# Releasing the first layer's expert scatters one by one

**Profile.** The page is one execution under the profiler, slowest core; times in us unless marked ns, Lnnn a source line. Parts: engine busy times, 40 slices in busy tenths (PEclk is TensorE's granted clock), DMA queues, the critical chain, the costliest instruction groups (busy, mean ns, idle before and its releaser), DMA issues.

```text
span 656.6 us, 18958 instructions
## 1 busy us (share of the span) xinstructions
PE 482.1 (73%) x6235; PEld 333.3 (51%) x6235; DVE 514.3 (78%) x2562; ACT 312.4 (48%) x602; POOL 335.6 (51%) x332
## 2 busy tenths in 40 slices
PE   2344699998469999999999987888722899996000
PEld 1334588886335555555555544555422688875000
DVE  6889788888679898989898977988547688888412
ACT  1011588886135555555555542444301688884000
POOL 2677775164465454545555022046777400377773
PEclk9999999999769999999999997788855899998555
DMA  9951466564917171727262525001111555575422
GB/s 265 362 157 50 121 194 175 157 166 121 298 51 252 50 245 60 232 71 225 74 218 74 193 66 193 1 28 47 53 49 56 143 142 144 158 194 142 126 74 64
DMA packets 107230, 90.21 MB, mean 137 GB/s; under 512 B 11025, under 2 KB 99474, under 8 KB 106770
## 3 DMA queue, kind: packets, MB, share of 16 engines
q1 hardware_dynamic: 72850, 59.86, 29.5%
q0 software_dynamic: 8192, 16.79, 9.0%
q10 hardware_dynamic: 26112, 12.59, 6.6%
HBM read 47.25 MB, written 41.94 MB: 136 GB/s over the span
## 4 chain that ended last, share of the span: by engine, by line
PE 45%; DVE 26%; issue 10%; POOL 9%; ACT 4%; DMA 4%; SPq 1%; DVEq 1%; ACTq 0%; POOLq 0%
PE banks L1524 12%; DVE by_token L795 7%; POOL by_token L486 5%; PE banks L1535 5%; PE banks L1512 4%; POOL rows_by_expert L541 3%; PE banks L1458 3%; PE banks L1314 3%; PE banks L1290 2%; PE banks L1264 2%; PE banks L1450 2%; PE banks L1239 2%; DVE by_token L919 2%; PE banks L1255 1%; PE banks L1292 1%
## 5 line engine op out<-in xcount | busy, mean ns | idle before, releaser
L795 DVE CUSTOM_DVE_ANT_0 by_token<-banks,konst_sb 128x128 f32<-128x128 f32 (+1 forms) x512 | 147.1, 353 | 11.8 <-PE banks L1214 10.9
L541 POOL DMA_INDIRECT rows_by_expert<-by_token,posi x120 | 118.5, 988 | 56.8 <-issue 35.4
L628 ACT ACTIVATE pT<-banks 128x1536 f32<-128x1536 f32 x64 | 92.8, 1450 | 49.2 <-PE banks L1292 49.2
L1524 PE MATMUL banks<-xT,pT 128*64 128x128 f32 x1536 | 107.9, 284 | 3.1 <-DVE gT L1132 2.7
L729 ACT ACTIVATE pT<-w_experts 128x384 f32 x192 | 90.0, 516 | 22.7 <-DMA tab<-tabc 6.8
L486 POOL DMA_INDIRECT yg<-results_by_tile,tilepos x64 | 61.7, 964 | 76.1 <-PE banks L1292 32.7
L486 POOL DMA_INDIRECT by_token<-results_by_tile,tilepos x64 | 61.2, 957 | 69.0 <-DMA results_by_tile<-ysb 49.8
L1524 PEld LDWEIGHTS banks<-xT,pT 128*64 128x64 f32 x1536 | 84.5, 140 | 20.0 <-issue 19.5
L1535 PE MATMUL banks<-pT,gT 128*64 128x128 f32 x768 | 59.0, 275 | 3.0 <-DVE ysb L1146 3.0
L1146 DVE TENSOR_TENSOR ysb<-banks,w_experts 128x128 f32<-128x128 f32 x192 | 46.6, 283 | 15.4 <-issue 10.6
L622 ACT ACTIVATE mT<-banks 128x256 bf16<-128x256 f32 x64 | 24.5, 383 | 70.8 <-PE banks L1239 70.8
(11 more groups left out here) (159 smaller groups left out, 1020.1 us busy)
## 6 DMA issues: line engine op xcount, KB each, us to landing
xt<-rows_by_expert SPq DMA_DIRECT2D x192, 64.0 KB
results_by_tile<-ysb ACTq DMA_DIRECT2D x96, 128.0 KB
q_stack<-q_by_part SPq DMA_DIRECT2D x8, 1024.0 KB, 7.0
k_stack<-k_by_part SPq DMA_DIRECT2D x8, 1024.0 KB, 7.0
q_by_part<-q_parts SPq DMA_DIRECT2D x16, 384.0 KB, 3.0
k_by_part<-k_parts SPq DMA_DIRECT2D x16, 384.0 KB
x_resident<-in_x SPq DMA_DIRECT2D x8, 256.0 KB, 5.6
w_experts<-in_w_gu SPq DMA_DIRECT2D x1, 2048.0 KB, 10.7
```

Source lines behind the costliest of these rows:

```text
L541: pool.indirect_dma_start(out=rows_dram, out_offset=bass.IndirectOffsetOnAxis(ap=posi[:, c:c + 1], axis=0), in_=rows_of(f, q)[:, i, :], in ...
L628: nc.scalar.activation(pT[:, s % 2, :], banks[:, 3:6, :].rearrange("p a q -> p (a q)"), ACT.Exp, scale=SCALE).then_inc(a_exp, 1)
L795: last = nc.vector.tensor_tensor_reduce(masked[:, (3 * g + qt) * P:(3 * g + 2 * qt + 1) * P], of, lag, 1.0, NEG * NEG_BELOW, ALU.add, ALU. ...
L1524: last = nc.tensor.matmul(bank[2 + k % 2][h * HALF:(h + 1) * HALF, at:at + P], w_tile[:, 2 * k + i, which * F + h * HALF:which * F + (h + ...
```

**Old kernel.**

- time, median of 3 runs: 660.08 us (658.86 to 660.75)
- the profiled execution's own time: 658.51 us
- its span: 656.6 us
- busy: PE, DVE, ACT, POOL: 482.1, 514.3, 312.4, 335.6 us
- mean granted TensorE clock: 0.897
- POOL, the scatter line of both layers (x120 recorded): 118.5 us, 988 ns each

**Reference program.**

```
def _moe_forward(x, Wg, bg, Wgu, bgu, Wd, bd):
    xt = x.reshape(-1, h)
    logits = xt @ Wg.T + bg
    top_vals, top_idx = jax.lax.top_k(logits, TOPK)
    rw = jax.nn.softmax(top_vals.astype(jnp.float32), axis=-1).astype(xt.dtype)
...
    gate = jnp.minimum(gate, LIMIT)
    up = jnp.clip(up, -LIMIT, LIMIT)
    glu = gate * jax.nn.sigmoid(gate * ALPHA)
    gated = (up + 1.0) * glu
    out_e = jnp.einsum('tef,efh->teh', gated, Wd) + bd[None]
    out = jnp.einsum('teh,te->th', out_e, cw)
...
x = x + 0.5 * _L0_ffn_ref(_layernorm(x, axis=-1), ...)
x = x + _L0_attn_ref(_layernorm(x, axis=-1), ...)
x = x + 0.5 * _L0_ffn_ref(_layernorm(x, axis=-1), ...)
```

**Change tried.** In the first layer each of the 64 scatters gets a release condition of its own. Side one's 32 wait for steps of the router up to group 7: position, normalised rows, mask, rank and, from q = 3 on, transposed rows, four or five to a step. The last group of reciprocal roots on POOL now stands behind four scatters instead of eight. Side two's first four wait for the second table and for the first pair's transposes, gate/up products and down product; its other 28 wait for finished expert pairs, from the second to the twentieth of the first pass, three scatters for two pairs. The second layer keeps its order and has no added waits.

```diff
-                def scatter(q):
-
-                    pool.wait_ge(s_pos, f * NQ + q + 1)
-                    for i in range(QUAD):
-                        for k in range(TOPK):
-                            c = (QUAD * q + i) * TOPK + k
-                            pool.indirect_dma_start(
-                                out=rows_dram, out_offset=bass.IndirectOffsetOnAxis(ap=posi[:, c:c + 1], axis=0),
-                                in_=rows_of(f, q)[:, i, :], in_offset=None).then_inc(s_scat[q // QSIDE], 16)
+                def scatter(those, paces=None):
+
+                    for j in those:
+                        q, c = j // (QUAD * TOPK), j
+                        if j % (QUAD * TOPK) == 0:
+                            pool.wait_ge(s_pos, f * NQ + q + 1)
+                        if paces is not None:
+                            pool.wait_ge(*paces[j - those[0]])
+                        pool.indirect_dma_start(
+                            out=rows_dram, out_offset=bass.IndirectOffsetOnAxis(ap=posi[:, c:c + 1], axis=0),
+                            in_=rows_of(f, q)[:, j // TOPK % QUAD, :], in_offset=None).then_inc(s_scat[q // QSIDE], 16)
 
                 if f == 0:
                     for group, (lo, hi) in enumerate(GROUPS[:-1]):
                         root(group, lo, hi)
-                    scatter(0)
+                    by_router = [pace for q in range(NQ - 1)
+                                 for pace in ((s_pos, q + 1), (s_xn, min(q + 3, NQ)), (s_mask, q + 2), (s_rank, q + 2), (s_xnT, min(q + 3, NQ)))[0:4 + (q >= 3)]]
+                    scatter(range(0, 4), by_router[0:4])
                     root(len(GROUPS) - 1, *GROUPS[-1])
-                    for q in range(1, NQ):
-                        scatter(q)
+                    scatter(range(4, 32), by_router[4:32])
+                    by_pairs = [(s_table, 2), (s_xTp, 1), (s_gu, 1), (s_y, 1)] + [(s_y, 2 + j * 2 // 3) for j in range(28)]
+                    scatter(range(32, 64), by_pairs)
...
```

More of the change, by code:

```diff
@@ L590, in _ @@
                     for q in range(MERGED - 1):
-                        scatter(q)
+                        scatter(range(q * QUAD * TOPK, (q + 1) * QUAD * TOPK))
                     root(MERGED // 2, MERGED, NQ)
                     for q in range(MERGED - 1, NQ):
-                        scatter(q)
+                        scatter(range(q * QUAD * TOPK, (q + 1) * QUAD * TOPK))
                     for q in range(NQ):
```

**Estimate beforehand.** The prediction took the path to run through the router on DVE and PE, then PE in the expert passes. It summed 660.1 + 5.8 + 6.3 = 672.2, less 0.7, to 671.5 us, range 667 to 677.

**Outcome.** Run time went up by 2.4%.

The changed kernel takes 675.85 us against 659.51 us (medians of 8 runs each, including the 3 behind the 660.08 us shown above): a ratio of 1.0245, with a 95% interval of 1.0219 to 1.0271. It is 16.3 us slower. The profiled execution took 676.67 us, its span is 674.8 us, and its mean granted clock is 0.897, as before. The two profiled executions lie 18.2 us apart, so their rows add up to somewhat more than the medians.

A forecast was written before the change was run, and what follows sets the result against it.

The forecast's parts named there:

- a backlog: Side one on POOL: scatter 24 waits until 62.0 us, seven follow at 0.96 + 0.30 us each, last starting near 70.9.
- the opening: Start of the first expert pass on PE: loads 7.6 us later, less about 1.7 us slack, so about 5.8 us late.
- side two's sum: Before the second pass: 35.1 us of scatters, 3.3 landing, 2.6 load, 41.0 against 34.7, so 6.3 us of PE stall.
- both terms: The two delays added to 660.1 us: first pass opening 5.8 us late, PE stalling 6.3 us before the second pass.
- slots that absorb some: Early slots, expected to absorb some of the delay; 0.7 us taken off the sum of 672.2.
- The rival: Router: spaced scatters shorten its semaphore-bound steps, side one lands before the table is ready; 658 us, faster given 0.04.
- credit: PE beside 16 scatters: busy for all 20.00 us, so moving them frees nothing there; nothing booked.

**Why the size fell short: right in direction, one start time missed.**

**The main cause.** The sorted rows are written by 32 scatters for each half of the tokens (a side), and the load queue waits for all 32 of a side. With the release conditions the last scatter of each side ends later. With both sets PE's first row transposes come 7.7 us late (79.44 us against 71.75), and PE then stands still for 5.43 us before the second pass's first rows. 7.7 and 5.4 are 13.1 of the 16.3 us. Matmuls at half speed behind that second stall (1.8 us) and a wait of 0.50 us for the second pair's rows at the first pass's opening (it costs 0.4) make 15.3 by the second pass's third pair. With side one's conditions alone the kernel took 668.35 us, with side two's alone 665.69, against 660.15.

**The mechanism was forecast and held.** The forecast said that the change takes no work away and delays both passes through the load queue's wait: 671.5 us, between 667 and 677. The time was 675.85.

**Side one was mis-sized.** The forecast put the last scatter's start at 70.9 us by starting a backlog at the seventh mask (62.0 us), as if POOL were up to date by then. It started at 73.91, 3.0 us later. POOL had worked without a pause since 50.4 us and was late by then: early conditions had it idle four times, before the scatters at 26.2 and 28.8 and at 47.8 and 50.4, and a back-to-back chain never makes that up. With only the first four scatters held back the last one still started 5.3 us later than before and the kernel took 663.70 us.

**A miscount hid a part of it.** The forecast read the scatter at 63.20 us as side one's last and so took 3.3 us from its end to the loads. The last one was at 64.46, and the lag is 2.07 us before the change and 2.08 after. This error of 1.2 us went the other way: the opening was forecast 5.8 us late (its own terms add up to 5.9) and measured 7.7. The same lag stood in side two's sum. That the time still fell into the range is in part luck: without the miscount both terms would have come out 1.2 us smaller, further from what was measured. The Trainium skill, "DMA: Bandwidth & Descriptors", section "Anatomy of one DMA — SWDGE (gpsimd) path", gives about 2.0 us as the fixed part of a DMA issued on this path, most of it the write receipt. The lag of 2.07 to 2.08 us from the end of POOL's instruction to the first load agrees in size; no run here shows what it consists of.

**Side two was right to a microsecond.** The forecast had 6.3 us of stall: the start at the second finished pair, 28 scatters until 35.1 us behind it, and 5.9 us more until PE has its rows. Measured were 5.43 us of stall. The scatters ended 35.7 us behind the second pair's last product (89.44 to 125.14), 0.6 more than forecast, and the rows came 4.5 us after that, 1.4 less, of which the miscounted lag is 1.2. With side two's conditions alone the stall was 5.46. Releasing all 28 at the second pair left it at 5.39 in one trace and 5.85 in another, and side by side the medians were 676.51 and 676.78 us: the start costs, the spacing doesn't.

**The slow matmuls behind the stall were left out.** After the 5.43 us of rest the first 16 gate and up products took 1.98 us instead of 1.09, at a granted clock of 0.50, which is 1.2 GHz, and 1.8 us were lost within two pairs. At the seam to attention PE's pause of 3.23 us, 2.92 before the change, was followed by a clock of 0.65 where the kernel before kept 1.00; attention started 17.1 us late. The forecast also took 0.7 us off for slots that absorb some; the rows show none that did. The Trainium skill, "TensorE: Matmul & The Clock Gate", section "What's actually happening", calls the throttled clock the default that activity lifts. The 0.50 after the stall agrees. Whether all the time beyond 15.3 us is such clock isn't shown: side two's conditions alone came out at 5.5 us, little more than the bare stall.

**The rival was wrong.** It said that spacing the scatters would shorten the router's steps and let side one land in time. The router's last rank product came at 67.79 us after the change and at 67.41 before; with side two's scatters alone moved out of the router it came at 67.30 and the first pass opened 0.3 us earlier. In the expert pass DVE gains nothing either: in the kernel before, its first gate product took 420 ns on average beside scatters (84 to 105 us) and 421 without them (107 to 125 us). No credit beyond the 0.3 us showed.

**What to carry to other kernels.**

When a consumer waits for the last of a group of transfers, pace them only within the slack of that last one, and work the slack out from arrival to use. Here it was 1.8 us: the first loads land 2.49 us after the queue starts, so at 69.97 before the change, and PE used the rows at 71.75. Count the instructions that the wait covers one by one before reading its lag. An engine that works back to back up to its last item doesn't recover an early wait, so look for the first gap, not the last condition. A pace that is faster than the engine, here 1.22 us against 1.26, is only a start time.

**What the hardware showed beyond expectation.**

At the opening of the first pass, before and after the change, 16 gate and up products took 1.98 us, twice the 1.09 of the steady slots, while the profile's granted clock said 1.00:

```profile
74.00:78.00 4.00, 4.00 (x30) 2.74 (x26) 2.47 (x5) 2.03 (x6) 3.08 (x4) 1.00 0.38 117
```

(a window of the kernel before, columns as above). Behind the second stall the same doubled duration came with 0.50. Here two slots in a row doubled under a column of 1.00, so read the duration of a known group beside the column. That the clock was the lower one there too is likely by the equal 1.98 us, but not shown. A scatter took 0.96 us in most cases, and a few took 1.4 to 2.0 us without a wait in front of them; what lengthened those is open.
